# Ten of sixteen sums of routed rows move from the constants stage into the steps of Mamba's front end

**Trace summary.** How to read it: one execution, slowest core, us unless ns; L and a number is a source line. 1 busy time by engine, 2 the same in 40 slices (tenths; PEclk the granted TensorE clock), 3 DMA queues, 4 the chain that set the end, 5 groups by cost and what they waited for, 6 DMA issues and landing times. The chain is left out here.

```text
span 2042.4 us, 35046 instructions
## 1 busy us (share of the span) xinstructions
PE 1708.1 (84%) x10299; PEld 1059.0 (52%) x10299; DVE 1444.6 (71%) x2813; ACT 1284.9 (63%) x2150; POOL 747.2 (37%) x863
## 2 busy tenths in 40 slices
PE   5799999999999996666729999668888888888777
PEld 4566667666666663444517777533333333333232
DVE  3466666666666652777747777429999999999688
ACT  2255555555555554566627777247877878778688
POOL 0022222222222222455636777424444444444222
PEclk8799999999999997888759999769999999999799
DMA  7232332332333224011153333410000000000001
GB/s 224 64 77 70 76 76 69 77 75 72 74 74 77 70 61 43 30 37 38 41 96 91 94 95 93 134 62 1 1 1 0 1 1 1 0 0 1 0 36 46
DMA packets 124348, 111.17 MB, mean 54 GB/s; under 512 B 26224, under 2 KB 116400, under 8 KB 123568
## 3 DMA queue, kind: packets, MB, share of 16 engines
q1 hardware_dynamic: 110560, 88.04, 17.5%
q0 software_dynamic: 9216, 19.02, 2.9%
q10 hardware_dynamic: 4496, 3.36, 0.8%
HBM read 31.51 MB, written 28.51 MB: 29 GB/s over the span
## 5 line engine op out<-in xcount | busy, mean ns | idle before, releaser
L556 POOL TENSOR_SCALAR_AFFINE_SELECT prob<-prob 128x512 f32<-128x512 f32 x256 | 163.1, 637 | 605.7 <-ACT prob L504 605.7
L2117 DVE TENSOR_TENSOR_SCAN K_s<-A_s,psD_s 128x514 f32<-128x514 f32 x262 | 317.3, 1216 | 26.0 <-ACT A_s L1945 23.3
L504 ACT ACTIVATE prob<-psT 128x768 f32<-128x768 f32 x256 | 207.6, 811 | 177.4 <-PE psT L343 173.8
L1825 PE MATMUL psY_s<-M_s,diag 128*128 128x512 f32 x520 | 285.0, 631 | 39.7 <-POOL M_s L2048 39.7
L597 DVE TENSOR_REDUCE mx<-psS 128x2 f32<-128x256 f32 x256 | 108.7, 425 | 191.6 <-PE psS L328 189.2
L1811 PE MATMUL psC_s<-Ch,sel_s 128*128 128x512 f32 x262 | 176.9, 676 | 37.2 <-DVE M_s L2125 33.6
L1338 POOL DMA_INDIRECT rows_out<-yr_b,slot_b x160 | 161.7, 1011 | 87.1 <-issue 51.0
L1945 ACT ACTIVATE A_s<-dtx,negA 128x512 f32<-128x512 f32 x264 | 183.0, 713 | 0.2
L600 DVE TENSOR_REDUCE mx<-psS 128x2 f32<-128x512 f32 x256 | 174.2, 680 | 0.0
L1086 POOL DMA_INDIRECT rows_in<-HT_m,idx_m x128 | 129.3, 1010 | 119.3 <-DVE HT_m L1192 83.3
L2125 DVE TENSOR_TENSOR M_s<-K_s,psC_s 128x512 f32<-128x512 f32 x229 | 151.6, 662 | 6.7 <-PE psC_s L1811 6.7
(11 more groups left out here) (389 smaller groups left out, 4363.0 us busy)
## 6 DMA issues: line engine op xcount, KB each, us to landing
Q<-Qh SPq DMA_DIRECT2D x512, 64.0 KB, 2.0
Q<-Ql SPq DMA_DIRECT2D x256, 64.0 KB, 2.0
rows_b<-rows_in SPq DMA_DIRECT2D x44, 260.0 KB, 2.8
M_s<-rows_out SPq DMA_DIRECT2D x8, 512.0 KB, 4.5
tp<-rows_out SPq DMA_DIRECT2D x8, 512.0 KB, 4.4
out<-X SPq DMA_DIRECT2D x16, 256.0 KB, 2.0
X<-in_x SPq DMA_DIRECT2D x1, 3584.0 KB, 16.4
rows_out<-yr_b,slot_b POOLq DMA_INDIRECT x160, 2.4
```

The source lines that it names most:

```text
L504: nc.scalar.activation(prob[:, p % 4, :], psT[:, 0:768], ACT.Exp).then_inc(exp_done, 1)
L556: nc.gpsimd.affine_select(out=near, in_=near, compare_op=ALU.is_ge, fill=zero, base=0, pattern=[[0, 2], [0, 2], [1, P]], channel_multiplier=-1
L1825: nc.tensor.matmul(psY[:, par, :], diag[:, k, :], M[:, k % 4, :], start=(k == 0), stop=(k == NST - 1)).then_inc(acc_done, 1)
L2117: nc.vector.tensor_tensor_scan(K[:, k % 4, :, :].rearrange("p s t -> p (s t)"), A[:, k % ADEEP, :, :].rearrange("p s t -> p (s t)"), steps ...
```

**Old kernel.**

| | us |
|---|---|
| time, median of 3 runs | 2036.49 |
| time of the profiled execution | 2044.12 |
| its span, first to last instruction | 2042.4 |
| constants stage, first sum on TensorE to the last addition to X | 1306.0 to 1344.1 |
| front end of tiles 0 and 1, up to the first scan | 1344.4 to 1381.5 |
| VectorE busy in 1381.4 to 1500.0 (118.6 us) | 111.86 |
| TensorE busy over the span | 1708.1 (84%) |

**Task.**

```python
# end of layer 0: shared and routed experts, TOP_K = 2
routed = jnp.einsum('te,teh->th', w, y)
x = x + gb * (shared + routed)
# start of layer 1
h = _layernorm(x, axis=-1) * (1 + ca) + sa
z = x @ W_z.T                       # inside the mixer x is h
params = x @ W_params.T
dt_unproj = params[..., :r]
C_proj = params[..., r + n:]
dt = jax.nn.softplus(dt_unproj @ W_dt.T + b_dt)
u = silu(causal_conv(x, conv_w))
h_new = A_tilde * h + B_tilde * u   # scan over the tokens, per state n
y = jnp.einsum('bln,blen->ble', C_proj, h)
```

**Patch.** The helpers `fetch_routed`, `routed_sum` and `sums` move out of the constants block, and their semaphores live on. The constants block sums tiles 0 to 5 (`AHEAD = 6`) and issues the fetches of tiles 0 to 9. The sums of tiles 6 to 15 stand in TensorE's and VectorE's programs between the steps of the front end for tiles 0 and 1; SyncE issues the last six fetches in that block. The buffers for fetched rows are now K and M (before: M and `tp`), and TensorE waits for the last addition before its first `spread_c`, which writes the same PSUM banks.

```diff
@@ -1599,6 +1599,40 @@
         psX, psM, psC, psY, psD = pb("psX_s", 1), pb("psM_s", 1), pb("psC_s", 2), pb("psY_s", 2), pb("psD_s", 2)
         steps = psD[:].rearrange("p b c -> p (b c)")[:, 0:SPT * ROW]
 
+        DEEP, AHEAD = 4, 6
+        pair = lambda a: a.rearrange("p (s k c) -> p s k c", s=SUB, k=2)
+        K_flat, M_flat = K[:].rearrange("p k s t -> p (k s t)"), M[:].rearrange("p k t -> p (k t)")
+        routed = [pair(flat[:, i * 2 * MT:(i + 1) * 2 * MT]) for flat in (K_flat, M_flat) for i in range(2)]
+        sum_done, routed_done = [ctx.enter_context(nc.semaphore(n)) for n in ("s_sum_done", "s_routed_done")]
+        took = [ctx.enter_context(nc.semaphore(f"s_took{i}")) for i in range(DEEP)]
+
+        def fetch_routed(sp, t):
+            if t >= DEEP:
+                sp.wait_ge(sum_done, t - DEEP + 1)
+            sp.dma_start(routed[t % DEEP], S.rows_out[2 * t * MT:2 * (t + 1) * MT, :].rearrange(
+                "(s p k) c -> p s k c", p=P, k=2)).then_inc(took[t % DEEP], 16)
+
+        def routed_sum(dve, t):
+            dve.wait_ge(sum_done, t + 1)
+            for s in range(SPT):
+                x = S.X[:, (t * SPT + s) * SEQ:(t * SPT + s + 1) * SEQ]
+                last = nc.vector.scalar_tensor_tensor(x, psC[:, t % 2, s * SEQ:(s + 1) * SEQ],
+                                                      S.mod[0][:, GB, t * SPT + s:t * SPT + s + 1], x,
+                                                      ALU.mult, ALU.add)
+            last.then_inc(routed_done, 1)
+
+        def sums(pe, t):
+            at = t % DEEP
+            pe.wait_ge(took[at], 16 * (t // DEEP) + 16)
+            if t >= 2:
+                pe.wait_ge(routed_done, t - 1)
+            for s in range(SUB):
+                cols = psC[:, t % 2, s * P:(s + 1) * P]
+                for k in range(2):
+                    last = nc.tensor.matmul(cols, routed[at][:, s, k, :], S.ident[:], start=(s == 0 and k == 0),
+                                            stop=(s == SUB - 1 and k == 1))
+            last.then_inc(sum_done, 1)
+
         with ExitStack() as pre:
             sem = lambda n: pre.enter_context(nc.semaphore(n))
             expd, vstep, made, filled = map(sem, ["s_expd", "s_vstep", "s_made", "s_filled"])
@@ -1608,20 +1642,12 @@
             sel0 = pre.enter_context(nc.sbuf_tensor("sel0_s", [P, NST, P], F32))
             onesq = pre.enter_context(nc.sbuf_tensor("onesq", [P, P], F32))
             some = pre.enter_context(nc.sbuf_tensor("some", [P, 1], F32))
-            DEEP = 4
-            routed = ([M[:, 2 * i:2 * i + 2, :].rearrange("p a (b k c) -> p (a b) k c", b=2, k=2) for i in range(2)]
-                      + [tp[:, 2 * i:2 * i + 2, :, :].rearrange("p a s (k c) -> p (a s) k c", k=2) for i in range(2)])
-            sum_done, routed_done = map(sem, ["s_sum_done", "s_routed_done"])
-            took = [sem(f"s_took{i}") for i in range(DEEP)]
             with nc.Block() as block:
 
                 @block.sync
                 def _(sp):
-                    for t in range(NT):
-                        if t >= DEEP:
-                            sp.wait_ge(sum_done, t - DEEP + 1)
-                        sp.dma_start(routed[t % DEEP], S.rows_out[2 * t * MT:2 * (t + 1) * MT, :].rearrange(
-                            "(s p k) c -> p s k c", p=P, k=2)).then_inc(took[t % DEEP], 16)
+                    for t in range(AHEAD + DEEP):
+                        fetch_routed(sp, t)
 
                 @block.gpsimd
                 def _(pool):
@@ -1662,22 +1688,13 @@
                         ins.then_inc(vstep, 1)
                         dve.wait_ge(vstep, n[0])
 
-                    def routed_sum(t):
-                        dve.wait_ge(sum_done, t + 1)
-                        for s in range(SPT):
-                            x = S.X[:, (t * SPT + s) * SEQ:(t * SPT + s + 1) * SEQ]
-                            last = nc.vector.scalar_tensor_tensor(x, psC[:, t % 2, s * SEQ:(s + 1) * SEQ],
-                                                                  S.mod[0][:, GB, t * SPT + s:t * SPT + s + 1], x,
-                                                                  ALU.mult, ALU.add)
-                        last.then_inc(routed_done, 1)
-
                     nc.vector.memset(wdt[RDT:P, :], 0.0)
                     nc.vector.memset(dtu[RDT:P, :], 0.0)
                     nc.vector.memset(Ch[4 * NST:P, :, :].bitcast(F32), 0.0)
                     for i in range(2):
                         nc.vector.memset(csT[i][4 * NST:P, :].bitcast(F32), 0.0)
-                    for t in range(4):
-                        routed_sum(t)
+                    for t in range(2):
+                        routed_sum(dve, t)
                     dve.wait_ge(expd, 1)
                     dve.wait_ge(filled, 3)
                     nc.vector.tensor_scalar(negA[:], ea[:], -1.0, None, ALU.mult)
@@ -1692,8 +1709,8 @@
                     for k in range(NST):
                         last = nc.vector.tensor_scalar(diag[:, k, :], S.ident[:], cst[:, k:k + 1], None, ALU.mult)
                     after(last)
-                    for t in range(4, NT - 4):
-                        routed_sum(t)
+                    for t in range(2, 4):
+                        routed_sum(dve, t)
                     nc.vector.tensor_copy(sel[:], sel0[:])
                     dve.wait_ge(made, 1)
                     after(nc.vector.tensor_copy(csT[0][0:4 * NST, :], psM[0:4 * NST, 0, 0:P]))
@@ -1701,30 +1718,18 @@
                                             ALU.subtract)
                     after(nc.vector.tensor_reduce(some[:], psX[:, 0, 0:NST], AX, ALU.max))
                     after(nc.vector.tensor_scalar(any_small[:], some[:], 0.5, None, ALU.is_gt))
-                    for t in range(NT - 4, NT):
-                        routed_sum(t)
+                    for t in range(4, AHEAD):
+                        routed_sum(dve, t)
 
                 @block.tensor
                 def _(pe):
-                    def sums(t):
-                        at = t % DEEP
-                        pe.wait_ge(took[at], 16 * (t // DEEP) + 16)
-                        if t >= 2:
-                            pe.wait_ge(routed_done, t - 1)
-                        for s in range(SUB):
-                            cols = psC[:, t % 2, s * P:(s + 1) * P]
-                            for k in range(2):
-                                last = nc.tensor.matmul(cols, routed[at][:, s, k, :], S.ident[:], start=(s == 0 and k == 0),
-                                                        stop=(s == SUB - 1 and k == 1))
-                        last.then_inc(sum_done, 1)
-
-                    for t in range(NT - 5):
-                        sums(t)
+                    for t in range(4):
+                        sums(pe, t)
                     pe.wait_ge(vstep, 5)
                     nc.tensor.transpose(psM[0:4 * NST, 0, 0:P], cs4[:].rearrange("p r n -> p (r n)"), S.ident[:])
                     nc.tensor.matmul(psX[:, 0, 0:NST], onesq[:], is_small[:], start=True, stop=True).then_inc(made, 1)
-                    for t in range(NT - 5, NT):
-                        sums(t)
+                    for t in range(4, AHEAD):
+                        sums(pe, t)
 
         names = ["xc_done", "sq_done", "var_done", "lnv_done", "rstd_done", "xn_done", "h_done",
                  "z_done", "c_done", "chi_done", "clo_done", "dtu_done", "dtuc_done", "dt_done", "ax_done",
@@ -1772,6 +1777,11 @@
 
         with nc.Block() as block:
 
+            @block.sync
+            def _(sp):
+                for t in range(AHEAD + DEEP, NT):
+                    fetch_routed(sp, t)
+
             @block.tensor
             def _(pe):
                 def centered(t, first=False):
@@ -1830,16 +1840,29 @@
                     pe.wait_ge(xn_done, n + 3)
                     nc.tensor.matmul(psX[:, 0, :], wout[:], yo[:], start=True, stop=True).then_inc(o_done, 1)
 
-                for t in range(2):
-                    centered(t, first=(t == 0))
-                    if t == 1:
-                        pe.wait_ge(x_read, 1)
-                    var(t, first=True)
-                    c_product(t)
-                    dt_down(t)
-                    dt_up(t)
-                    if t == 0:
-                        z_product(0, first=True)
+                centered(0, first=True)
+                sums(pe, 6)
+                var(0, first=True)
+                sums(pe, 7)
+                sums(pe, 8)
+                c_product(0)
+                sums(pe, 9)
+                dt_down(0)
+                sums(pe, 10)
+                dt_up(0)
+                sums(pe, 11)
+                z_product(0, first=True)
+                sums(pe, 12)
+                centered(1)
+                pe.wait_ge(x_read, 1)
+                sums(pe, 13)
+                var(1, first=True)
+                sums(pe, 14)
+                c_product(1)
+                sums(pe, 15)
+                dt_down(1)
```

(9 more changed lines are left out.)

**Outcome.** Run time went down by 1.0%.

| | before | after |
|---|---|---|
| time, median of 4 runs each, us | 2036.28 (2035.7 to 2037.17) | 2014.4 (2012.22 to 2017.65) |
| ratio of after to before | | 0.9895 (95%: 0.9883 to 0.9908) |
| first sum to the first product of the front end (constants stage) | 38.4 | 20.6 |
| first product of the front end to the first scan | 37.1 | 32.2 |
| first scan to the first product of the RWKV stage (the loop) | 540.5 | 539.6 |

The kernel became 21.9 us faster; by the interval between 18.7 and 23.8 us (2036.28 times 0.0092 and 0.0117). In the two traces the stretch from the first sum to the first scan fell from 75.5 to 52.8 us: 17.8 us in the constants stage and 4.9 us in the front end.

The account below looks back on a forecast made before the run. The prediction took TensorE to limit the constants stage and no engine to be full in the front end; -18.7 us there and +1 us here, about -18 us, gave 2018.5 us, range 2012 to 2026.

Parts of the forecast that it names:

- The stretch removed: Constants stage, where TensorE is the limit: ten sums of 1.87 us leave it, 18.7 us less.
- The delay by the sums in the chain: Front end of tiles 0 and 1: sums fit TensorE's gaps only partly, about 4.5 us at full clock, about 15 at lower.
- the sum ahead of the product that leads down to dt: Front end, tile 0: this sum pushes the chain back by some 0.5 us at the product for dt.
- What the shorter products give back: Front end: if fuller TensorE keeps the higher clock, eight products on the path fall from 2.08 us by some 1.0 each, 8 back.
- The clock of the front end: Front end: higher clock for most of tile 0, a mixture in tile 1, so about +1 us.
- a clock held throughout: Front end: the favourable end of the forecast, with the higher clock kept, changes the stage by -4 us.
- The mixture: Front end, tile 1: both clock levels occur, as TensorE waits for ScalarE's gates; part of the +1 us.
- The way to the other side: Front end: low clock throughout, sums waiting for VectorE's additions; grows over 20 us, time near 2041 us; slower 0.03.
- The sum: Whole kernel: -18.7 us from the constants stage and +1 us from the front end, about -18 us.
- the front end's term: Front end of tiles 0 and 1: about +1 us, between -4 us (clock held) and +15 us (clock low).

**Why the prediction was right, and where a term of it was wrong.**

**The main cause of the outcome, 21.9 us:** ten of sixteen sums left a stage in which TensorE was the limit, which shortened it from 38.4 to 20.6 us, and the place that they went to had room for them and more, because their load kept TensorE at its full clock: the front end fell from 37.1 to 32.2 us instead of growing. The two stages of the pair of traces add up to 22.7 us.

**The stretch removed: right.** It was forecast at 18.7 us, ten sums of 1.87 us. The pair of traces shows 17.8 us. Stages of this kind vary with the clock that a sum behind a wait happens to get. In five traces with six sums the stage took 16.6, 16.7, 17.6, 19.3 and 20.6 us, mean 18.2; in three with sixteen 36.3, 38.4 and 39.3 us, mean 38.0. The difference of the means is 19.8 us. Sixteen sums took 39.3 us in a trace with a wait of 0.80 us for fetched rows; the other differences are the clock's. The changed kernel's own trace has the longest of the five: its last two sums took 6.76 us at the low clock, the same two in a kernel with an identical constants stage 3.81 us.

**The delay by the sums in the chain: right in kind, nearly three times too large.** About 4.5 us at the full clock were forecast. Followed step by step in the two traces, the sums push the chain back by 0.6 us at the first variance product, 0.1 at the first product for C, 0.7 at the product that expands dt and 0.2 at the second variance product, 1.6 us in all. The forecast also had 0.5 us for the sum ahead of the product that leads down to dt. That sum costs nothing, because ScalarE ends later than TensorE there. The first row is of the kernel before, where ScalarE waits 0.42 us for that product before it copies the result; the next ones are of the kernel after, where it comes from its four convolution activations without a wait:

```profile
1357.49 0.58 ACT L1906 COPY dtu<-psM_s 64x512 f32<-64x512 f32 x1 [0.42 <-PE psM_s L1803]
```

```profile
1328.31 2.56 ACT L1950 ACTIVATE tp<-H_s,conv 128x512 f32<-128x512 f32 x4
...
1330.77 0.57 ACT L1929 COPY dtu<-psM_s 64x512 f32<-64x512 f32 x1
...
1339.85 1.28 ACT L1962 ACT_TABLE_LOAD   x1
...
1341.14 0.60 ACT L1898 ACTIVATE sq_s<-psX_s 128x512 f32<-128x512 f32 x1
```

**What the shorter products give back: right in size, not all of it arrives.** Some 8 us were forecast for eight products on the path. They took 16.6 us before and 8.4 us after, 8.2 us less. But the chain became only 6.5 us shorter by it: at the product down to dt of either tile ScalarE's convolution activations now end last, and at the centering of tile 1 its load of an activation table does (it ends at 1341.13, and the square follows at 1341.14). Of the 1.0 us by which each of these three products shrank, 0.5, 0.5 and 0.3 us arrive. 6.5 less 1.6 us is the 4.9 us.

**The clock of the front end: the step that failed.** The prediction took the higher clock for most of tile 0 and a mixture in tile 1, where TensorE waits for ScalarE, and put the front end at about +1 us. It measured -4.9 us, where -4 us had been given for a clock held throughout; against the four front ends without the load (35.8, 36.1, 36.2 and 37.1 us) it is -3.6 to -4.9 us. The mixture was argued from a window of the constants stage with a clock of 0.84, said to have one short wait in it. It has none (TensorE busy 10.30 of 10.40 us): the wait of 2.76 us lies ahead of it, and the sums of the changed kernel leave no wait of that length in the front end. The granted clock was 1.00 in the whole stage against 0.53 before, and the products of tile 1 took 1.02 to 1.13 us too, behind waits of 1.85 and 1.51 us: those waits were shortened by the sums from 4.57 and 3.29 us. With filler matmuls that nobody reads added to the kernel before in the same ten places, and all sixteen sums still ahead of them, the front end took 32.1 us at a clock of 1.00. With the sums left out and nothing in their place it took 36.1 us at 0.56. So the load on TensorE is the cause, shown in both directions. Buffers and helpers moved alone gave a ratio of 1.0001. The Trainium skill (TensorE: Matmul & The Clock Gate, What's actually happening) says that the lower level is the default and that activity of the array releases it; these runs agree, at 0.53 to 0.63 without the load and 0.95 to 1.00 with it.

**The way to the other side did not happen.** It needed the low clock throughout and sums that wait for additions standing behind a step of the chain. In the front end TensorE's waits of any size were for ScalarE (1.85, 1.51 and 0.95 us), none for VectorE's additions.

**The sum.** -18.7 + 1, about -18, gave 2018.5 us; the median was 2014.4, inside 2012 to 2026. The range had room for a clock held throughout (-18.7 - 4 from 2036.5 is 2013.8), and that case came. The 4.1 us between forecast and median are less than the error of the front end's term (5.9 us), and the variation of the constants stage between traces, 3 to 4 us, is larger than the rest; no finer split can be read from these times.

The whole kernel's time never showed the clock's share by itself. The kernel before with fillers had a ratio of 0.9993 (0.9976 to 1.001) where 0.998 was expected. With the ten sums left out and nothing in their place the ratio was 0.9898 (0.9879 to 0.9917), against 0.9895 for the changed kernel, which does them: in their new place they cost nothing that can be seen. And of the two kernels without the ten sums the one with fillers was 2.2 us faster, within the scatter. The 4.9 us are a reading of stages in the traces.

**What to carry to other kernels.**

Work that keeps one engine full in a stage of its own can move into a latency-bound chain elsewhere, in pieces of the size of that engine's waits. If the engine is TensorE, look at the granted clock of the chain first: where it is at the lower level, price both the delay by the pieces (1.6 us here) and the shorter products (6.5 us), because the second can be the larger. At each product ask which engine ends last once it is shorter. When an experiment takes instructions out ahead of a loop, compare the loop itself before reading the total, and keep the number of instructions in each engine's program if it moved.

**What the runs showed of the hardware beyond that.**

**A turn of the loop on VectorE depends on what stands ahead of the loop.** The loop has eight passes and so seven turns. With VectorE's ten additions to X (20 instructions and their waits) taken out ahead of the loop, its idle time at each turn rose from 1.2 to 1.5 us to 3.3 to 3.9 us, and the loop from 539 to 555 us, with and without extra matmuls in TensorE's program. With the additions put back the loop took 538.5 us. In the kernel before, where all sixteen additions stand in the block ahead, it took 540.5 us. The longer turn holds one more fetch of instructions: the two longer loops moved 48 packets of instructions and the six others 41, seven more for seven turns, and a packet lies in each of their seven gaps, about 2 us before VectorE goes on, where the changed kernel has none in six of its seven. The packets do not say for which engine they are, so that VectorE waits for its instructions there is the reading that fits, and not shown by itself. Whether it depends on where the loop's instructions come to lie was not tried (they could be moved by instructions that do nothing) and stays open.

**The moment at which the clock changes is not fixed by TensorE's instructions and waits.** Two sums behind the same wait of 2.76 us took 5.32 us in one kernel and 3.81 us in another with the same instructions on TensorE there; two behind a wait of 0.57 us took 6.76 and 3.81 us. The Trainium skill (TensorE: Matmul & The Clock Gate, What's actually happening) says that the point of transition varies between runs, and these rows agree. The constants stage with six sums varied by 4.0 us between traces (16.6 to 20.6 us), 3.9 us of it in the first two and the last two sums.
